# Gradient sweep of an audio tower: tokenizer and moments one pair further ahead, four small reorderings

### What does this kernel compute?

```python
p = reduce_window(x, -inf, max, window (1, 2, 1), strides 1, 'SAME')       # running maximum of two rows
h = conv(p, blur_kernel, strides 2, 'SAME', per channel)                     # three taps: the tokenizer
xn = (h - mean(h)) / sqrt(var(h) + 1e-5)                                    # a layer norm
keys, queries, values = xn @ Wk, xn @ Wq, xn @ Wv
alr = sigmoid(xn @ Wlr + blr) * 0.1
# _lmm: twice x = x + silu(x @ Ws[i] + bs[i])
gWs, gbs = grad(sum(mean((_lmm(Ws, bs, keys) - values) ** 2) * alr))        # over all tokens
nWs, nbs = adamw_step(Ws, gWs), adamw_step(bs, gbs)
h = h + _lmm(nWs, nbs, queries)
h = h + ffn(layernorm(h))                                                   # 8 experts, mixed by a gate
```

### What was edited?

The running maximum runs 4 pairs ahead, the tokenizer 3 and the moments and the reciprocal deviation (`rstd`) 2; the fill of the pipeline has one step more. The norm's shift, `-mean * rstd`, is made by three small ScalarE instructions in the place of one on VectorE, and the normalization stands before `t0` on ScalarE. There `s0` and `c0` move behind the copy of `dz1_t`. On VectorE the running maximum moves from behind `dz0` to behind `dz1`, the statistics and their aggregation move up around `m1`, `u` stands before `m0`, and the two sums for the bias gradients become one over `dz`, which holds `dz0` and `dz1` side by side, ahead of the low half of `x_t`. The store of h and the loads of the rows follow the new lags.

The diff, with the renamed lags of the store and of the loads left out and the indentation shortened:

```diff
-mv = sb("mv", [TOK, 2, 2])
+mv = sb("mv", [TOK, 2, 2, 2])
 var_eps = sb("var_eps", [TOK, 2, 1])
 rstd = sb("rstd", [TOK, 2, 2, 1])
-shift = sb("shift", [TOK, 2, 2, 1])
+shift = sb("shift", [TOK, 2, 1])
+minus_mean = sb("minus_mean", [TOK, 2, 1])
 xn = sb("xn", [TOK, 3, 2, D])
...
 diff = sb("diff", [TOK, 2, D])
-dz1 = sb("dz1", [TOK, 2, 2, D])
+dz = sb("dz", [TOK, 2, 2, 2, D])
 dz1_t = sb("dz1_t", [128, 2 * KT, TP])
 back = sb("back", [TOK, 2, D])
-dz0 = sb("dz0", [TOK, 2, 2, D])
 dz_sum = sb("dz_sum", [TOK, 2, 2, D])
...
 def gradient_steps(step):
-for t in (-3, -2, -1):
+for t in (-4, -3, -2, -1):
     step(Duo(0, t))
...
-            b, d = s.batch(-1), s.at(-1)
+        if s.has(-2):
+            b, d = s.batch(-2), s.at(-2)
...
     def tokenize(s):
-        d = s.at(-2)
+        d = s.at(-3)
         h = hbuf[:, 2 * d:2 * d + 2, :]
         tap = [pool[:, 4 * d + c:4 * d + c + 3:2, :] for c in range(3)]
         last = taps[:, 3] if d == DUOS - 1 else taps[:, 2]
-        po.wait_ge(pooled, s.n(-2))
-        if s.has(DUOS - 2):
-            po.wait_ge(xn_ready, s.n(DUOS - 2))
-            po.wait_ge(h_stored[d], 16 * s.batch(-2))
+        po.wait_ge(pooled, s.n(-3))
...
         po.tensor_tensor(h, h, tap2[:, :, :], ALU.add).then_inc(tok_ops, 1)
     def step(s):
-        if s.has(-1):
-            po.wait_ge(mv_ready, s.n(-1))
-            po.tensor_tensor(var_eps[:, :, :], mv[:, :, 1:2],
+        if s.has(-2):
+            po.wait_ge(mv_ready, s.n(-2))
+            po.tensor_tensor(var_eps[:, :, :], mv[:, s.slot(-2, 2), :, 1:2],
                              ln_eps[0:TOK, :].unsqueeze(1).broadcast_to([TOK, 2, 1]),
                              ALU.add).then_inc(eps_added, 1)
-            po.wait_ge(eps_added, s.n(-1))
-            if s.has(1):
-                po.wait_ge(xn_ready, s.n(1))
-            po.tensor_tensor(rstd[:, s.slot(-1, 2)], var_eps[:, :, :],
+            po.wait_ge(eps_added, s.n(-2))
+            if s.has(0):
+                po.wait_ge(xn_ready, s.n(0))
+            po.tensor_tensor(rstd[:, s.slot(-2, 2)], var_eps[:, :, :],
                              minus_half[0:TOK, 0:2].unsqueeze(2), ALU.pow).then_inc(rstd_ready, 1)
-        if s.has(-2):
+        if s.has(-3):
             tokenize(s)
...
                 last = nc.scalar.activation(scaled_diff[:, k, v, :], diff[:, v, :], ACT.Copy,
                                             scale=rate[:, k, v, :])
             last.then_inc(scaled_ready, 1)
+        if s.has(-1):
+            k, d = s.slot(-1, 2), s.at(-1)
+            act.wait_ge(rstd_ready, s.n(-1))
+            if s.has(0):
+                act.wait_ge(shift_ready, s.n(0))
+            nc.scalar.activation(minus_mean[:, :, :], mv[:, k, :, 0:1], ACT.Copy,
+                                 scale=-1.0).then_inc(mean_ready, 1)
+            act.wait_ge(mean_ready, s.n(-1))
+            if s.has(0):
+                act.wait_ge(xn_ready, s.n(0))
+            for v in range(2):
+                last = nc.scalar.activation(shift[:, v, :], minus_mean[:, v, :], ACT.Copy,
+                                            scale=rstd[:, k, v, :])
+            last.then_inc(shift_ready, 1)
+            act.wait_ge(shift_ready, s.n(-1))
+            if s.has(2):
+                act.wait_ge(g0_added, s.n(2))
+            for v in range(2):
+                last = nc.scalar.activation(xn[:, s.slot(-1, 3), v, :], hbuf[:, 2 * d + v, :],
+                                            ACT.Identity, scale=rstd[:, k, v, :],
+                                            bias=shift[:, v, :])
+            last.then_inc(xn_ready, 1)
         if s.has(0):
             act.wait_ge(kz_filled, s.n(0))
             if s.has(1):
                 act.wait_ge(m0_ready, s.n(1))
             nc.scalar.activation(t0[:, :, :], kz[:, 1], ACT.Tanh, scale=0.5).then_inc(t0_ready, 1)
-            nc.scalar.activation(s0[:, :, :], kz[:, 1], ACT.Silu).then_inc(s0_ready, 1)
-        if s.has(0):
-            act.wait_ge(s0_ready, s.n(0))
-            nc.scalar.activation(c0[:, :, :], s0[:, :, :], ACT.Copy, bias=-1.0).then_inc(c0_ready, 1)
         if s.has(1):
             act.wait_ge(dz1t_filled, s.n(1))
             if s.has(2):
                 act.wait_ge(dx_filled, s.n(2))
             nc.scalar.copy(dz1_t[:, :, 0:TOK], four(p_tr)[:, :, 0:TOK]).then_inc(dz1t_ready, 1)
         if s.has(0):
+            if s.has(1):
+                act.wait_ge(x1_ready, s.n(1))
+            nc.scalar.activation(s0[:, :, :], kz[:, 1], ACT.Silu).then_inc(s0_ready, 1)
             act.wait_ge(v_filled, s.n(0))
             if s.has(1):
                 act.wait_ge(rate_ready, s.n(1))
             nc.scalar.activation(rate_raw[:, :, :], v_out[:, :, D:D + 1], ACT.Tanh,
                                  bias=half_rate[:, :], scale=0.5).then_inc(raw_rate_ready, 1)
-        if s.has(-1):
-            k, d = s.slot(-1, 2), s.at(-1)
-            act.wait_ge(shift_ready, s.n(-1))
-            if s.has(2):
-                act.wait_ge(g0_added, s.n(2))
-            for v in range(2):
-                last = nc.scalar.activation(xn[:, s.slot(-1, 3), v, :], hbuf[:, 2 * d + v, :],
-                                            ACT.Identity, scale=rstd[:, k, v, :],
-                                            bias=shift[:, k, v, :])
-            last.then_inc(xn_ready, 1)
-        if s.has(0):
+            act.wait_ge(s0_ready, s.n(0))
+            nc.scalar.activation(c0[:, :, :], s0[:, :, :], ACT.Copy, bias=-1.0).then_inc(c0_ready, 1)
             act.wait_ge(raw_rate_ready, s.n(0))
             if s.has(2):
                 act.wait_ge(scaled_ready, s.n(2))
             nc.scalar.activation(rate[:, s.slot(0, 2)], rate_raw[:, :, :], ACT.Copy,
                                  bias=1.0).then_inc(rate_ready, 1)
-        if s.has(0):
             act.wait_ge(x1t_filled, s.n(0))
             if s.has(1):
                 act.wait_ge(z1_filled, s.n(1))
...
-        d = s.at(-3)
+        d = s.at(-4)
         c = d // 2
-        dve.wait_ge(x_loaded[c], (s.batch(-3) + 1) * (64 if c == CHUNKS - 1 else 16))
-        if s.has(DUOS - 4):
-            dve.wait_ge(tok_ops, s.n(DUOS - 4) * TOK_OPS)
+        dve.wait_ge(x_loaded[c], (s.batch(-4) + 1) * (64 if c == CHUNKS - 1 else 16))
...
                 dve.wait_ge(scaled_ready, s.n(2))
             nc.vector.tensor_tensor(diff[:, :, :], u[:, :, :], s1[:, :, :],
                                     ALU.add).then_inc(diff_ready, 1)
+        if s.has(-2):
+            d = s.at(-2)
+            dve.wait_ge(tok_ops, s.n(-2) * TOK_OPS)
+            for v in range(2):
+                last = nc.vector.bn_stats(stats[:, v, :], hbuf[:, 2 * d + v, :])
+            last.then_inc(stats_ready, 1)
+        if s.has(1):
             dve.wait_ge(t1_ready, s.n(1))
             dve.wait_ge(c1_ready, s.n(1))
             if s.has(2):
                 dve.wait_ge(dz1_ready, s.n(2))
+            if s.has(-2):
+                dve.wait_ge(stats_ready, s.n(-2))
+                if s.has(0):
+                    dve.wait_ge(xn_ready, s.n(0))
             nc.vector.scalar_tensor_tensor(out=m1[:, :, :], in0=t1[:, :, :], scalar=1.0, in1=c1[:, :, :],
                                            op0=ALU.subtract, op1=ALU.mult).then_inc(m1_ready, 1)
-        if s.has(-1):
-            d = s.at(-1)
-            dve.wait_ge(tok_ops, s.n(-1) * TOK_OPS)
+        if s.has(-2):
+            if not s.has(1):
+                dve.wait_ge(stats_ready, s.n(-2))
+                if s.has(0):
+                    dve.wait_ge(xn_ready, s.n(0))
             for v in range(2):
-                last = nc.vector.bn_stats(stats[:, v, :], hbuf[:, 2 * d + v, :])
-            last.then_inc(stats_ready, 1)
+                last = nc.vector.bn_aggr(mv[:, s.slot(-2, 2), v, :], stats[:, v, :])
+            last.then_inc(mv_ready, 1)
         if s.has(1):
             k = s.slot(1, 2)
...
             dve.wait_ge(scaled_ready, s.n(1))
             if s.has(3):
                 dve.wait_ge(g1_added, s.n(3))
-            nc.vector.scalar_tensor_tensor(out=dz1[:, k], in0=m1[:, :, :], scalar=2.0,
+                dve.wait_ge(summed, s.n(3))
+            nc.vector.scalar_tensor_tensor(out=dz[:, k, 1], in0=m1[:, :, :], scalar=2.0,
                                            in1=scaled_diff[:, k], op0=ALU.subtract,
                                            op1=ALU.mult).then_inc(dz1_ready, 1)
+        if s.has(-4):
+            pool_rows(s)
         if s.has(0):
             k = s.slot(0, 2)
...
             if s.has(2):
                 dve.wait_ge(g1_added, s.n(2))
             nc.vector.tensor_tensor(x1[:, k], kz[:, 0], s0[:, :, :], ALU.add).then_inc(x1_ready, 1)
-        if s.has(1):
-            dve.wait_ge(dz1_ready, s.n(1))
-            if s.has(-1):
-                dve.wait_ge(stats_ready, s.n(-1))
-            nc.vector.tensor_tensor(dz_sum[:, 1], dz_sum[:, 1], dz1[:, s.slot(1, 2)], ALU.add)
-        if s.has(-1):
-            if not s.has(1):
```

(92 more changed lines are left out.)

2 lines of the change are left out of this document (removed).

### What does the profiler show before the change?

The page is one execution under the profiler, slowest core; times in us unless marked ns, Lnnn a source line. Parts: engine busy times, 40 slices in busy tenths (PEclk is TensorE's granted clock), DMA queues, the critical chain, the costliest instruction groups (busy, mean ns, idle before and its releaser), DMA issues.

```text
span 2682.7 us, 40908 instructions
## 1 busy us (share of the span) xinstructions
PE 2533.8 (94%) x14090; PEld 2188.5 (82%) x14090; DVE 1738.8 (65%) x3062; ACT 1547.7 (58%) x2513; POOL 655.2 (24%) x613
## 2 busy tenths in 40 slices
PE   3999999999956999999999999999999999999998
PEld 3777777777745888888888888888888888888887
DVE  3888888888746565656565665656556565655654
ACT  2444444454424666666666666666666666666665
POOL 4655656556424011011101111011101101110100
PEclk8999999999977999999999999999999999999999
DMA  4232232322233001010101101010100101010000
GB/s 130 78 107 87 85 95 89 102 83 74 56 104 90 32 9 62 9 47 31 47 32 31 40 16 39 31 47 31 47 24 16 58 12 47 31 47 16 13 19 9
DMA packets 115499, 135.73 MB, mean 51 GB/s; under 512 B 54327, under 2 KB 105370, under 8 KB 113362
## 3 DMA queue, kind: packets, MB, share of 16 engines
q1 hardware_dynamic: 115362, 133.68, 15.9%
HBM read 72.22 MB, written 49.15 MB: 45 GB/s over the span
## 4 chain that ended last, share of the span: by engine, by line
PE 67%; DVE 2%; ACT 1%; issue 1%; SPq 0%; POOL 0%; DMA 0%; ACTq 0%; DVEq 0%; POOLq 0%
PE p L1498 58%; PE p_r L1498 7%; DVE h2s L1330 1%; PE p_r L1562 1%; PE p_r L1572 1%; ACT h2s L1241 0%; PE p_r L1611 0%; SPq L1110 0%; ACT ffn_w L1298 0%; POOL ffn_w L1221 0%; DMA h1f<-in_L_ffn_W_dram 0%; PE p_r L1606 0%; DVE xn L1383 0%; PE p_r L1586 0%; SPq L1118 0%
## 5 line engine op out<-in xcount | busy, mean ns | idle before, releaser
L1498 PE MATMUL p<-ffn_w,h2s 128*125 128x256 f32 x4608 | 602.7, 282 | 4.3 <-DVE h2s L1330 4.2
L1498 PEld LDWEIGHTS p<-ffn_w,h2s 128*125 128x125 f32 x4608 | 582.9, 186 | 28.5 <-issue 6.1
L1498 PE MATMUL p<-xt_use,ffn_w 128*128 128x500 f32 x2304 | 558.9, 391 | 0.0
L1498 PE MATMUL p<-h1s,ffn_w 128*128 128x500 f32 x2304 | 553.0, 389 | 0.9 <-DVE h1s L1330 0.9
L1236 ACT ACTIVATE h2f<-p,bn_shift,bn_scale 128x500 f32<-128x500 f32 x384 | 295.5, 770 | 423.7 <-PE p L1498 423.6
L1330 DVE TENSOR_TENSOR h2s<-h2f,h2s 128x500 fp32r<-128x500 f32 x384 | 275.1, 719 | 363.2 <-ACT h2s L1241 363.2
L1498 PEld LDWEIGHTS p<-xt_use,ffn_w 128*128 128x128 f32 x2304 | 428.9, 188 | 87.4 <-issue 3.7
L1498 PEld LDWEIGHTS p<-h1s,ffn_w 128*128 128x128 f32 x2304 | 420.0, 188 | 75.3 <-DVE h1s L1330 1.3
L1330 DVE TENSOR_TENSOR h1s<-h1f,h1s 128x500 fp32r<-128x500 f32 x384 | 262.0, 687 | 310.1 <-ACT h1s L1241 309.3
L1323 DVE SCALAR_TENSOR_TENSOR acc<-p,gate,acc 125x256 f32<-125x256 f32 x768 | 333.1, 477 | 71.3 <-PE p L1498 65.8
L1236 ACT ACTIVATE h1f<-p,bn_shift,bn_scale 128x500 f32<-128x500 f32 x384 | 295.5, 770 | 78.6 <-PE p L1498 78.6
(11 more groups left out here) (214 smaller groups left out, 3224.6 us busy)
## 6 DMA issues: line engine op xcount, KB each, us to landing
x_dram<-x_t SPq DMA_DIRECT2D x96, 250.0 KB, 5.4
xin<-x_dram SPq DMA_DIRECT2D x23, 1000.0 KB, 5.7
h_dram<-hbuf SPq DMA_DIRECT2D x48, 250.0 KB
xt_use<-xt_new SPq DMA_DIRECT2D x12, 1000.0 KB, 9.9
out_dram<-acc SPq DMA_DIRECT2D x24, 500.0 KB
hin<-h_dram SPq DMA_DIRECT2D x46, 250.0 KB
rows<-in_x_dram SPq DMA_DIRECT2D x8, 1250.0 KB
rows<-in_x_dram SPq DMA_DIRECT2D x8, 1000.0 KB
```

The lines of the kernel that those rows point to most:

```text
L1498: last = mm(dst, left(h, k), right(g, k), start=(n == 1), stop=(n == 3 * KT), skip_group_check=True)
```

### What were the times without the change?

| | |
|---|---|
| median of 3 runs | 2685.83 us (2685.01 to 2685.91) |
| profiled execution: time / span | 2684.71 us / 2682.7 us |
| 400 to 500 us (gradient sweep): PE, PEld, DVE busy | 93.19, 76.94, 87.48 us |
| the same stretch: ACT, POOL busy; granted clock | 48.56, 61.71 us; 1.00 |
| 700 to 750 us and 750 to 800 us (end of the sweep, new weights): PE busy of 50 | 45.99, 25.65 us |

### Did it help?

The kernel now needs 2.5% less time.

The changed kernel takes 2617.89 us (median of 4 runs, 2615.61 to 2618.44), against 2685.67 us for the kernel before; the ratio is 0.9746, 95% interval 0.973 to 0.9763. That is 67.8 us off, where 52 had been forecast, and inside the stated range.

A forecast was written before the change was run, and what follows sets the result against it. It took TensorE, 93% busy and held by the cross-engine chain moments, rstd, shift, normalization, to bound the gradient sweep. From 2685.8 us, minus 57 for the steps, plus 5 for the fill, it forecast 2634 us, range 2612 to 2664.

The forecast's parts named there:

- The step's gain: Gradient sweep: 1.25 us a step of TensorE's waits for the normalized tile and dz1 saved, about 57 us over 45 steps.
- The fill, +5 us: Pipeline fill: statistics, an aggregation and a running maximum come first, so the first products start about 5 us later.
- VectorE just fits beside TensorE, no price: Gradient sweep's step: VectorE loses the shift, stays a close second to TensorE and just fits; no time added.
- the strongest way to a slower kernel: Tokenizer slows VectorE, x_t's low half over 1 us late: 48 steps lose 0.6 us each, 2720 us; slower: chance 0.08.
- The gain comes from taking the norm's chain out of the step, which frees dz1 as well: Gradient sweep: moments and rstd a step early let ScalarE normalize during kz, and dz1 avoids a late VectorE; about 57 us.
- The rest of the program is untouched: Outside the gradient sweep: nothing changes, so no time is added or taken off.

### Why was the prediction right, and where its reasons were not?

**What made the kernel faster.** In the kernel before, the norm's chain across VectorE, GpSimd and ScalarE set each step of the gradient sweep. The first lines are of the kernel before, the others of the kernel after; each pair is the end of kz (the step's first products on TensorE) and the transposes of the normalized tile:

```profile
412.23 0.28 PE L815 MATMUL p_kz<-bias,bias_on 128*125 128x256 f32 x1
...
419.75 0.62 PE L801 MATMUL p_tr<-eye,xn 125*128 125x125 f32 x4 [0.78 <-ACT x_t L560]
```

```profile
404.59 0.28 PE L814 MATMUL p_kz<-bias,bias_on 128*125 128x256 f32 x1
...
410.48 0.59 PE L800 MATMUL p_tr<-eye,xn 125*128 125x125 f32 x4
```

Between them lie 419.75 - 412.51 = 7.24 us before and 410.48 - 404.87 = 5.61 us after, 1.63 of the 1.66 us by which the step became shorter (14.57 to 12.91 us). TensorE's wait for dz1, the gradient that it transposes right behind kz, lies inside this stretch, so before the change it ran beside the chain and did not come on top of it. The wait for dz1_t, behind it in the same stretch, was short (60 to 720 us: total us, times, longest us):

```profile
PEld p_zd L845 <- ACT dz_t L532: 5.4, 31, 0.2
```

But two more limits stood close behind the chain: VectorE's order, in which dz1 comes late, and x_t's low half, which the next kz needs, too if the maximum stands ahead of it; and ScalarE's s0 and c0 ahead of the copy of dz1_t, dz1's transpose, that TensorE needs. The change removes all three, and TensorE goes from 93.19 to 100.00 us busy in 100. With parts left as they were, the step stays longer: with VectorE's order alone 13.91 us (2660.1 us), with the norm ahead alone 13.95 to 14.25 us (2668.5), with both 13.59 us (2648.3), with everything but the place of s0 and c0 13.59 us (2647.5), with everything but the place of the maximum 13.65 us or more (2652.6), with everything but the joint sum 13.10 us or more (2628.8).

**The forecast of 2634 us was right in direction and range, and 16 us too high.** Its sum was 2685.8 - 57 + 5. That it came this near is in part luck: parts of the change to which it gave no price carry much of the gain.

- *The step's gain, counted as 1.25 us of the 1.67 us that TensorE's weight loads waited in a step for the normalized tile and for dz1.* This term was mis-sized. The reason for the cut, that some of the wait overlaps matmuls still running, did not hold: the step fell by 1.66 us, and first products to last products took 74.3 us less. The weight loads' waits (48.4 and 26.6 us, 75.0 together) were a good price for it; the matmuls' own waits in the same two places (31.7 and 12.2 us) come out too small, since the modelled end of a matmul lies past the time at which the next can begin: in the kernel after, kz ends at 404.87 us by the model and the next matmul begins at 404.71.
- *The fill, +5 us.* Right: the first products came 5.8 us later, because the second pair's statistics, which wait for its tokenizer, now stand before the first pair's low half of x_t.
- *VectorE just fits beside TensorE, no price.* Right: x_t's low half is done 1.28 us before it is taken up. That hangs on the maximum's new place: with the maximum alone put back behind dz0 and the sum, TensorE's weight loads waited 41.5 us in 42 steps for it, about 1 us each, and the kernel took 2652.6 us. So the strongest way to a slower kernel, a late low half of x_t, was the right thing to fear, and the reordering is what kept it off.
- *The gain comes from taking the norm's chain out of the step, which frees dz1 as well.* This was the failed step of the reasoning. The chain did set the step, but the prediction credited both waits to it, and its sum gave no price to a limit that would hold TensorE in the chain's place. With the chain ahead alone the kernel took 2668.5 us, 17.2 us off: TensorE's wait for the normalized tile was gone, and the one for dz1 grew from 26.6 to 57.0 us (44 steps). On top of VectorE's order the chain ahead brought 11.8 us.
- *ScalarE's reordering of s0 and c0 was not priced at all.* Undoing it alone costs 29.6 us. In the trace before, its wait looked like nothing, 5.4 us in 31 steps. The path from the end of kz to the copy of dz1_t took 2.25 us there, as in the kernel with s0 and c0 put back (2.26 us); TensorE merely came to it late, having waited for dz1.
- *The rest of the program is untouched.* Right: from the sum for the biases to the end it is 2682.7 - 750.5 = 1932.2 us before and 2613.6 - 681.2 = 1932.4 us after.

The gains depend on the order in which parts are added, as they do where limits are nearly equal: VectorE's order first 25.6 us, then the norm ahead 11.8, then s0 and c0 with the early statistics and u ahead of m0 30.4. The first 25.6 us are the chain too: with VectorE's order alone the wait for dz1 only gave way to one for dz1_t (24.0 us less, 25.0 more), while the wait for the normalized tile fell from 48.4 to 21.8 us, mainly since the sum of dz1 no longer stood in the chain. What the chain would cost if everything else were changed was not run, nor was the shift back on VectorE by itself.

### What carries over to other kernels?

When the engine that sets the time waits for several others in one step, add up its waits for the most that can be won, but don't credit one cause with them: follow each path in the step by itself from the same starting point, and price also the one whose wait is short only because the engine arrives late. A reordering that looks like tidying can be the part without which the rest gains little. Put an engine's free work where it waits anyway, and the work that others wait for ahead of it.

### What did the runs show of the hardware?

VectorE and GpSimd held each other up far more than their work explains, and in the rows read here only where both read SBUF. In the kernel before:

```profile
416.64 1.27 POOL L446 TENSOR_TENSOR hbuf<-pool,taps 125x512 f32<-125x512 f32 x1
...
416.70 1.23 DVE L702 SCALAR_TENSOR_TENSOR shift<-mv,rstd 125x2 f32<-125x2 f32 x1 [0.96 <-POOL rstd L466]
...
417.85 0.67 DVE L711 TENSOR_TENSOR u<-x,p_v 125x512 f32<-125x512 f32 x1
417.87 1.27 POOL L449 TENSOR_TENSOR tap<-pool,taps 125x512 f32<-125x512 f32 x1
```

The shift has two elements a partition and takes 1.23 us, ending with the GpSimd instruction beside it; u, which reads one operand from PSUM, takes 0.67 us beside a GpSimd instruction as long. The Trainium skill, SBUF — State Buffer, "Who interferes with whom", says that a VectorE instruction with two SBUF inputs and a GpSimd instruction that reads SBUF exclude each other, and that the later one waits until the first is done; these rows agree. It works the other way too: after the change rstd on GpSimd, also two elements, has a mean of 1.55 us (0.71 us before): the maximum now runs beside it, and rstd ends behind it (in one step the maximum from 403.81 to 405.03 us, rstd from 404.03 to 405.60). The three small ScalarE instructions that replace the shift take 0.19 and twice 0.29 us.
